# A three-layer feature-interaction kernel: transposes at the head of layer 2, row stores ahead of rep_b, pattern rows ahead of rep_a, GpSimd eight gathers ahead

### Which function is being tuned?

```python
B, M, D = (2048, 32, 16)                  # W0: (32, 32, 64), W1 and W2: (32, 64, 64)
e = jnp.stack([tbl_0[ids[:, 0]], ..., tbl_31[ids[:, 31]]], axis=1)
x0 = embeddings
xk = x0
outs = []
for W in (W0, W1, W2):
    xk = jax.nn.relu(jnp.einsum('bmd,bhd,mhk->bkd', x0, xk, W))
    outs.append(jnp.sum(xk, axis=2))
z = jnp.concatenate(outs, axis=1)
h = jnp.concatenate([z, dense_ctx], axis=1)
h = jnp.maximum(h @ W_top1 + b_top1, 0.0)
h = jnp.maximum(h @ W_top2 + b_top2, 0.0)
y = h @ W_top3
```

### What was edited?

The transposes of a new tile move within the matmuls of a layer: in the first loop step from slot 0 to slot 2 of layer 1, and in layer 2 from slot 2 to slot 3 (loop step 4), 1 (step 6) and 0 (steps 8 to 28); step 2 stays at slot 5. Where they stand at slot 0, ScalarE takes x0t ahead of layer 1's x_sb instead of behind it, and SyncE stores the rows of the tile's first step ahead of the load of rep_b and loads the pattern rows ahead of rep_a. The load of ids moves to the odd loop steps. GpSimd issues two more gathers in each of loop steps 4 to 7 and stays eight ahead from there on. At the start, the second tile's first 20 gathers instead of 28 stand ahead of GpSimd's first product, and ScalarE takes the second tile's x0t behind s_sb of layer 2.

```diff
@@ -34,8 +34,10 @@
          1: (("x", 0, 2), ("x", 2, 2), ("x", 4, 2), ("x", 6, 2), ("s", 2, 2), ("s", 4, 2), ("s", 6, 2)),
          2: (("x", 0, 2), ("x", 2, 2), ("x", 4, 2), ("x", 6, 2), ("s", 0, 2), ("s", 2, 2))}
 X_SLOTS = 4
-TURN_IN_FIRST = {1: (1, 0)}
-TURN_IN_SECOND = {s: (s // 2 + 1, 5 if s == 2 else 2) for s in range(2, STEPS - 2, 2)}
+TURN_IN_FIRST = {1: (1, 2)}
+TURN_SLOT = {2: 5, 4: 3, 6: 1}
+TURN_IN_SECOND = {s: (s // 2 + 1, TURN_SLOT.get(s, 0)) for s in range(2, STEPS - 2, 2)}
+AHEAD = 8
 IDS = 4
 F1, F2 = 512, 256
 NB = B // CH
@@ -61,6 +63,11 @@
     return 1 + sum(at <= s for at in TURN_IN_FIRST) + sum(at < s for at in TURN_IN_SECOND)
 
 
+def gathers_issued(s):
+
+    return min(M * TILES, M // 2 * (s + 5) + min(AHEAD, max(0, 2 * (s - 3))))
+
+
 def row_field(r):
 
     return r % FB + FB * (r // QUAD % (M // FB))
@@ -70,7 +77,7 @@
                        for lo, hi, shift in ((0, g, 0), (g, P // QUAD, 1)) if lo < hi)
 SINGLE_BLOCKS = tuple((g, i, i + 1, int(i >= g)) for g in range(P // QUAD) for i in range(QUAD // FB))
 PATTERN_COPIES = 3 * (P // QUAD) - 1
-SECOND_TILE_LEAD = 28
+SECOND_TILE_LEAD = 20
 
 
 def partner_row(p):
@@ -266,13 +273,20 @@
                                  .rearrange("p c n -> p (c n)"), partner_rows(s, lo, hi, shift))\
                         .then_inc(partner_in, 16)
 
-            def turned_rows(i):
+            def turned_rows(i, ahead_of_b=None):
 
                 store_rows(2 * i)
+                if ahead_of_b is not None:
+                    sp.wait_ge(slot_full, x_slots_end(2, ahead_of_b - 2))
+                    sp.wait_ge(pool_full[2], ahead_of_b - 1)
+                    load_b(ahead_of_b)
                 sp.wait_ge(rows_stored[0], 16 * ROWS_DMAS * (i + 1))
+                if ahead_of_b is not None:
+                    load_partner(2 * i)
                 for g in range(len(GROUPS)):
                     load_a(2 * i, g)
-                load_partner(2 * i)
+                if ahead_of_b is None:
+                    load_partner(2 * i)
                 store_rows(2 * i + 1)
 
             def store_z01(i):
@@ -317,16 +331,19 @@
                     store_z01(s // 2 - 1)
                 if s % 4 == 1 and s >= 5:
                     store_z2((s - 5) // 4)
-                sp.wait_ge(slot_full, x_slots_end(2, s - 1))
-                sp.wait_ge(pool_full[2], s)
-                load_b(s + 1)
-                if s in TURN_IN_SECOND:
-                    turned_rows(TURN_IN_SECOND[s][0])
-                elif s % 2 == 1 and s + 2 < STEPS:
+                if TURN_IN_SECOND.get(s, (0, 1))[1] == 0:
+                    turned_rows(TURN_IN_SECOND[s][0], s + 1)
+                else:
+                    sp.wait_ge(slot_full, x_slots_end(2, s - 1))
+                    sp.wait_ge(pool_full[2], s)
+                    load_b(s + 1)
+                    if s in TURN_IN_SECOND:
+                        turned_rows(TURN_IN_SECOND[s][0])
+                if s % 2 == 1 and s + 2 < STEPS:
                     for g in range(len(GROUPS)):
                         load_a(s + 2, g)
-                if s % 2 == 0 and s // 2 - 1 + IDS < TILES:
-                    load_ids(s // 2 - 1 + IDS)
+                if s % 2 == 1 and s // 2 + IDS < TILES:
+                    load_ids(s // 2 + IDS)
 
             sp.wait_ge(slot_full, slots_end(2, STEPS - 3))
             sp.dma_start(z_all[H:H + D, 1, :], dense_t).then_inc(mlp_in, 16)
@@ -367,10 +384,10 @@
                         bass.IndirectOffsetOnAxis(ap=ids_sb[:, i % IDS, m:m + 1], axis=0),
                     ).then_inc(gathered[i % 2], 16)
 
-            def gather_half(n):
-
-                if n < 2 * TILES:
-                    gather(n // 2, range(M // 2 * (n % 2), M // 2 * (n % 2 + 1)))
+            def gathers(lo, hi):
+
+                for i in range(lo // M, (hi + M - 1) // M):
+                    gather(i, range(max(lo - M * i, 0), min(hi - M * i, M)))
 
             def products(layer, s):
 
@@ -402,7 +419,7 @@
                 products(2, s)
                 if s >= 3 and s + 1 < STEPS:
                     products(1, s + 1)
-                gather_half(s + 4)
+                gathers(gathers_issued(s - 1), gathers_issued(s))
 
         @block.vector
         def _(dve):
@@ -731,9 +748,9 @@
             show_x(1, 1, (1, 0))
             show_s(1, 1, (1, 0))
             keep_x(2, 0)
-            take_x0t(1)
             keep_s(2, 0)
             keep_relu01(1, 0)
+            take_x0t(1)
             for s in range(1, STEPS + 1):
                 if s >= 2:
                     keep_relu2(s - 2)
@@ -747,9 +764,11 @@
                 if s < STEPS:
                     keep_x(2, s)
                     keep_s(2, s)
+                if TURN_IN_SECOND.get(s, (0, 1))[1] == 0:
+                    take_x0t(TURN_IN_SECOND[s][0])
                 if s + 1 < STEPS:
                     keep_x(1, s + 1)
-                    if s in TURN_IN_SECOND and s > 2:
+                    if s in (4, 6):
                         take_x0t(TURN_IN_SECOND[s][0])
                         show_x(1, s + 1, (2, s - 1))
                         keep_s(1, s + 1)
```

### Where does the old version spend its time?

How to read it: one execution, slowest core, us unless ns; L and a number is a source line. 1 busy time by engine, 2 the same in 40 slices (tenths; PEclk the granted TensorE clock), 3 DMA queues, 4 the chain that set the end, 5 groups by cost and what they waited for, 6 DMA issues and landing times. The chain is left out here.

```text
span 1316.7 us, 14285 instructions
## 1 busy us (share of the span) xinstructions
PE 1168.5 (89%) x5056; PEld 371.3 (28%) x5056; DVE 1114.0 (85%) x521; ACT 842.7 (64%) x894; POOL 917.7 (70%) x582
## 2 busy tenths in 40 slices
PE   0577989999899989999998999989999999999998
PEld 0322222323222222323222222323222222322343
DVE  0376979999899989999899989999899989999810
ACT  0556757686767657686766757686767667687432
POOL 7767887787777777887777787777777777544200
PEclk9988989999999999999899999999899989999999
DMA  2525263543525363544524363543525263533100
GB/s 48 163 83 162 96 197 134 181 152 133 188 77 165 108 198 133 182 152 138 191 75 148 119 197 133 182 152 130 197 74 165 105 197 133 180 148 104 39 6 1
DMA packets 88496, 176.68 MB, mean 134 GB/s; under 512 B 20740, under 2 KB 67588, under 8 KB 72280
## 3 DMA queue, kind: packets, MB, share of 16 engines
q1 hardware_dynamic: 72040, 171.53, 37.3%
q0 software_dynamic: 16384, 4.23, 3.8%
HBM read 156.28 MB, written 19.41 MB: 133 GB/s over the span
## 5 line engine op out<-in xcount | busy, mean ns | idle before, releaser
L505 PE MATMUL acc<-slot,w_sb 128*64 128x512 f32 x3840 | 889.0, 608 | 48.3 <-DVE slot L429 47.4
L365 POOL DMA_INDIRECT emb<-in_tbl,ids_sb x512 | 484.7, 947 | 152.5 <-issue 147.7
L505 PEld LDWEIGHTS acc<-slot,w_sb 128*64 128x64 f32 x3840 | 264.3, 139 | 659.4 <-issue 443.1
L386 POOL TENSOR_TENSOR pool_prod<-s_sb,rep_b 128x4096 f32<-128x4096 f32 x32 | 286.6, 8957 | 139.3 <-ACT s_sb L669 71.5
L429 DVE TENSOR_TENSOR slot<-x_ps,rep_a 128x2048 f32<-128x2048 f32 x128 | 286.7, 2280 | 29.3 <-ACT x_ps L678 25.8
L429 DVE TENSOR_TENSOR slot<-x_ps,rep_b 128x2048 f32<-128x2048 f32 x128 | 286.5, 2279 | 0.0
L669 ACT ACTIVATE s_sb<-x_sb 32x1024 f32<-32x1024 f32 x256 | 270.1, 1055 | 15.5 <-issue 11.4
L429 DVE TENSOR_TENSOR slot<-s_ps,rep_a 128x2048 f32<-128x2048 f32 x98 | 220.7, 2279 | 9.2 <-PE acc L505 4.8
L505 PE MATMUL acc<-pool_prod,w_sb 128*64 128x512 f32 x768 | 179.5, 603 | 13.7 <-POOL pool_prod L386 8.7
L429 DVE TENSOR_TENSOR slot<-tr,rep_a 128x2048 f32<-128x2048 f32 x62 | 139.0, 2283 | 58.0 <-issue 32.6
L657 ACT ACTIVATE x_sb<-acc 64x512 f32<-64x512 f32 x256 | 151.4, 591 | 26.2 <-PE acc L505 22.8
(11 more groups left out here) (61 smaller groups left out, 242.3 us busy)
## 6 DMA issues: line engine op xcount, KB each, us to landing
rep_b<-rows_dram SPq DMA_DIRECT2D x64, 1024.0 KB, 6.6
rep_a<-rows_dram SPq DMA_DIRECT2D x62, 1024.0 KB, 7.2
rows_dram<-x0t SPq DMA_DIRECT2D x128, 128.0 KB
partner<-rows_dram SPq DMA_DIRECT2D x480, 32.0 KB
emb<-in_tbl,ids_sb POOLq DMA_INDIRECT x512
w_sb<-in_W SPq DMA_DIRECT2D x2, 512.0 KB
rows_dram<-x0t SPq DMA_DIRECT2D x32, 32.0 KB
z_dram<-z SPq DMA_DIRECT2D x16, 64.0 KB
```

The source lines that it names most:

```text
L365: nc.gpsimd.indirect_dma_start(emb[i % 2][:, m, :], None, tables[m][:, :], bass.IndirectOffsetOnAxis(ap=ids_sb[:, i % IDS, m:m + 1], axis= ...
L386: nc.gpsimd.tensor_tensor(pool_prod[layer][:, :, :, :], s_sb[layer][:, :, :].unsqueeze(2).broadcast_to([P, 2, n, CH]), rep_tiles(s, t, n), ...
L505: last = nc.tensor.matmul(bank[H * c:H * c + H, :], weight, moving[:, c, :], start=start, stop=stop)
```

### How long did it take before?

| | |
|---|---|
| time, median of 3 | 1314.67 us (1314.54 to 1316.08) |
| profiled execution, its time | 1318.52 us |
| profiled execution, its span | 1316.7 us |
| PE busy | 1168.5 us (89%) |
| DVE (VectorE) busy | 1114.0 us (85%) |
| ACT (ScalarE) busy | 842.7 us (64%) |
| POOL (GpSimd) busy | 917.7 us (70%) |
| mean granted TensorE clock | 0.974 |

### What was expected?

VectorE was taken to set the pace, idle 79.5 us from 95 to 1240 us; 36 us from eleven pairs less 2 us at step 4, head 0, gave 34 us, so 1281 us, range 1266 to 1303.

### Faster or slower?

Run time went down by 3.8%.

| | before | after |
|---|---|---|
| time, median | 1315.38 us (1314.54 to 1316.75, 4 runs) | 1265.12 us (1264.11 to 1265.97, 4 runs) |
| profiled execution, its time | 1318.52 us | 1264.11 us |
| mean granted TensorE clock | 0.974 | 0.990 |

The ratio is 0.9617 (95% interval 0.960 to 0.9633): faster by 50.3 us.

What follows compares the result with a forecast made beforehand.

Steps and rivals of the forecast that it cites:

- VectorE sets the pace: Where the change acts, VectorE's products and sums leave only a few microseconds idle in a 74.24 us pair of steps.
- the chain from the transposes to the pattern rows: Turned tile: transposes, x0t, stores behind rep_b, pattern rows behind rep_a, late tr; VectorE loses 4.29 us.
- would come just in time: Layer 2 of a turned step: x_ps copied behind x0t, x_sb and s_sb, at 613.8, just when VectorE needs it.
- The way to the slower side: Pairs: just-timed x_ps, later rep_b and GpSimd without slack cost over 5 us a pair, about 1322 us; slower 0.07.
- a pair would gain 3.3 us: Eleven pairs from step 8 on: of about 4.8 us idle in each, 3.3 us go, 36 us together.
- what limits the gain: Pairs: GpSimd needs about 67 us of each; TensorE, at 0.95 of its clock, is busy 70.19 us of 75.
- the pair of step 4: Loses about 2 us by the later slot of its transposes.
- the head: Start of the kernel: product waits for 8 fewer gathers, but second tile's gathers end no sooner; 0 net.

### Why was the prediction right in kind and too small in size?

The main cause of the 50 us: in each of the 11 pairs of steps from step 8 on, VectorE, which sets the pace, had waited for the pattern rows of the newly turned tile (29.7 us in front of the products that read them and, a little later, 17.1 us in waits that followed from it), and after the change it waits once, for 1.5 us. The pairs went from 73.8 to 69.5 us each, 47.4 of the 54.4 us between the two traces. With nothing altered in the kernel before but that the pattern rows did not wait for the stores and stood ahead of rep_a, and so were issued 5.2 us sooner (from rows stored earlier, so with a false result), it took 1252.8 us and its pairs 69.3 us, without any wait of VectorE.

Point by point:

- That VectorE sets the pace and the chain from the transposes to the pattern rows makes it wait: right. The forecast places of the chain were good within 3 us: x0t taken 8.8 us after the start of VectorE's last products of tr (forecast the same), the stores' wait over at about +14.5 us (forecast about +17 us, 7 us sooner than before; it was 9 us sooner), tr copied from +27.2 us (pattern rows forecast to land at about +30 us).
- That x_ps, which ScalarE now copies behind x0t and x_sb, would come just in time: right. In the tile shown the copy ended at 596.01 us and VectorE began its products at 596.12 us without a wait. The way to the slower side that was built on it did not happen, since this delay did not grow.
- That a pair would gain 3.3 us, 36 us in all: this is the term of the sum that was mis-sized. The prediction took 3.3 us of about 4.8 us idle without working the share out, and named as what limits the gain GpSimd (67 us of work a pair) and TensorE (70.2 us busy of 75). The pairs gained 4.3 us each, 47.4 us in all: the idle time was 4.25 us a pair (46.8 us over 11), less than assumed, but all of it except 1.5 us went (the last 2 of the 47.4 us are VectorE's own busy time, 764.9 us before and 762.8 us after), and neither engine limited anything. TensorE's 70.2 us were taken at a granted clock of 0.95, and the low clock went away together with VectorE's idle time: in the run that only issued the pattern rows sooner, which leaves TensorE's program as it was, the granted clock over the pairs was 1.00 and TensorE's busy time 735 us, against 0.98 and 755 us before. After the change the pairs held 736 us of it, 66.9 us each. GpSimd's work with the pauses between its gathers was about 65 us a pair after the change, and it still waited 35 us for TensorE over the 11 pairs. An engine that is nearly full limits a gain only if its own work is longer than the new period; that was to be compared with the 69.3 us of a pair without idle time, and neither exceeded it.
- That the pair of step 4 loses 2 us by its later slot: too dark; steps 2 to 6 took 0.2 us more. Nothing was credited to the pair of step 6, which gained 2.6 us.
- That the head (all ahead of step 2) gives 0: off by 2.8 us. The last gather of the second tile indeed ended no sooner, but TensorE had not been at the transposes when it landed. In the trace before:

```profile
77.93 4.53 POOL L386 TENSOR_TENSOR pool_prod<-s_sb,rep_a 128x2048 f32<-128x2048 f32 x1
...
82.51 3.68 PE L505 MATMUL acc<-pool_prod,w_sb 128*64 128x512 f32 x8 [6.40 <-POOL pool_prod L386]
...
87.94 4.49 DVE L429 TENSOR_TENSOR slot<-x_ps,rep_a 128x2048 f32<-128x2048 f32 x2 [7.24 <-ACT x_ps L678]
...
92.28 1.09 PE L491 MATMUL tr<-ident,emb 128*64 128x128 f32 x8
...
113.80 4.49 DVE L429 TENSOR_TENSOR slot<-tr,rep_a 128x2048 f32<-128x2048 f32 x2 [10.38 <-ACT tr L630]
```

and in the trace after:

```profile
67.79 4.59 POOL L403 TENSOR_TENSOR pool_prod<-s_sb,rep_a 128x2048 f32<-128x2048 f32 x1
...
80.07 4.47 DVE L446 TENSOR_TENSOR slot<-x_ps,rep_a 128x2048 f32<-128x2048 f32 x2
...
88.69 1.09 PE L508 MATMUL tr<-ident,emb 128*64 128x128 f32 x8 [2.15 <-DMA emb<-in_tbl,ids_sb]
...
110.97 4.49 DVE L446 TENSOR_TENSOR slot<-tr,rep_a 128x2048 f32<-128x2048 f32 x2 [15.43 <-ACT tr L647]
```

TensorE had waited 6.40 us for GpSimd's first product, and the transposes came only at 92.28 us; with that product 10 us earlier they come at 88.69 us. VectorE's gap of 7.24 us went, and most of it came back in front of tr (10.38 us became 15.43 us). This part is read from the traces; no run took it alone.

By the traces the sum is 47.4 + 2.8 + 2.6 + 1.7 (the tail) - 0.2 us, about 54 us, and it was put at 34. Of the 20 us between them 11 lie in the term of the pairs and 9 in the others, each of which was put too low as well. The time fell 0.9 us below the range.

What the parts of the change are worth: three are needed together in the steady stretch. With any one of them left out, at most 4 us of the 50 were left. With the transposes at the head and the gathers ahead, but SyncE's old order with the stores behind rep_b, the kernel took 1317.1 us: the stores' landing is set by the 2 MB of rep_b ahead of them, not by x0t, 5.8 us earlier though it is. With the new queue order and the gathers ahead, but the transposes at their old place, it took 1312.5 us: rep_b, held behind the late x0t, makes VectorE wait about 4 us a pair instead. With both but no gathers ahead, 1330.3 us: TensorE stands 3.2 to 5.1 us in front of transposes whose embeddings are not there yet, and VectorE, which needs the matmuls behind them, waited 5.9 us a pair. Only the order of the pattern rows and rep_a is all but dispensable (1267.6 us without it against 1265.1 us). What stays open is how the 7 us of the head, steps 6 to 8 and the tail divide between slots, gathers and ScalarE's order.

### What carries over to other kernels?

When one engine is the pace and it waits at one place in the period, write the whole chain to that place in times since the engine's last use of the buffer, before and after; that lateness, with the waits that follow from it, is the gain, up to the point where the next engine's own work, not its busy share with waits and a low clock in it, exceeds the new period. In a shared queue a small store behind a large load inherits the load's transfer; moving the store ahead pays only if its data is ready before the load is due, or the load's reader waits instead. Before an engine with an in-order stream is given work earlier, its inputs have to be made earlier by as much.

### What did the runs show of the hardware that was not expected?

- Stores behind a load of 2 MB (two DMAs of 1024 KB) in the same queue: the wait for them ended 10.50 and 10.72 us after the load's issue, whether they began 2.40 or 1.03 us behind it. Ahead of it, the wait ended 4.62 us after they began.
- Waits of TensorE of 3.2 to 5.1 us, one in each pair (44.8 us over 11), cost VectorE more than themselves, 65.0 us or 5.9 us a pair, with a granted clock of 0.69 in the 8 us behind one such wait.
- VectorE ran 762 us with no idle time at all (762.00 of 762.00 us busy in 348 instructions), beside 735 us of TensorE and 625 us of GpSimd, in the run in which only the pattern rows were issued without the wait.
